# A transformer block on one core: attention with row-tiled new-key products, its output turned once a sequence and stored one sequence later

## The chip, the core and the metric

One NeuronCore of a Trainium2 chip runs the whole program in one launch. The metric is device time in microseconds of that launch. Five engines work in parallel, each through its own instructions in order: TensorE (PE), VectorE (DVE), ScalarE (ACT), GpSimd (POOL) and SyncE (SP, which here only issues DMAs). They meet only at semaphores.

## The reference, cut to what matters

Input: x of 64 sequences x 32 tokens x 512. Per sequence b the attention layer computes

```
q, k, v = x Wq', x Wk', x Wv'            # 32 / 8 / 8 heads of 128
q, k    = rope(rmsnorm(q)), rope(rmsnorm(k))
K = [k_cache[block_table[b]] (512 keys), k (32 new keys)]; V the same
scores = q K' / sqrt(128), cached keys >= seqlen[b] masked
o = softmax(scores) V                     # 4 query heads share one K/V head
x = x + o Wo'
```

Three small adapter layers (base weight plus low-rank pair chosen by sequence) follow. The change is almost all in the softmax-attention part.

## The kernel before, in words

Three functions run one after the other, with a barrier of all engines between them: `project` (q, k, v for all tokens, to DRAM), `attend` (attention, output o to DRAM) and `finish` (Wo and the adapters).

`attend` works in units: one unit is one sequence and one K/V head, 8 units a sequence, 512 units in all. The 128 rows of a unit are its 4 query heads x 32 tokens. Every engine runs the same list of steps n, and in step n works on units n, n-1, n-3 and so on, each at its lag:

- SP, once a sequence (`sequence(b)`, L680): `load_keys` of sequence b+1, when the last unit of sequence b-1 has been split (kq_lo_ready): the queries, the new keys and 16 pages of cached keys, 18 DMAs; in every second sequence `fetch_pages`, which loads 32 registers with page numbers; then `load_new_v`, 4 DMAs of the new values of b+1, when sequence b-1 is done; then the store of the second half of o. The store of the first half sits after the 12th page. In the first 8 sequences pages come from DRAM, and one DMA of 1 MB a sequence (L692) brings the key cache into SBUF; from then on pages are copied inside SBUF.
- ACT (L796): copies turned probabilities out of PSUM (n-5, L780), exponentials (n-3, L773), copies a finished half of o out (n-8, L794), rounds keys and queries to fp32r (n, L764).
- DVE (L858): 1/sum (n-4), adds the mask and takes the maximum (`mask_scores`, n-3, L836), multiplies the probabilities by 1/sum (n-4, L850 and L855), takes the rest of the fp32r split (`split_low`, n-1, L826).
- PE (L942): scores of unit n, six matmuls of 272 columns (L883 to L885), in two pairs of PSUM banks used in turn, so that the scores of n wait for the mask of n-2; four transposes of unit n-2 (L899); four products with V of unit n-3 (L923, two instructions each); and per group of 4 heads four products with the new values (L937, `weigh_new`), split over two steps.
- POOL: the mask of the next sequence, then four indirect gathers of V rows (L746), when the sequence two before is done.

The products with the new values use 128 rows of contraction: the four heads' probabilities lie in four bands of 32 rows, and the matrix of new values holds zeros outside a head's band. A half of o leaves PSUM already as (dimension, head x token), so nothing is turned.

The buffer `oT` has one place for each half of a sequence: its writer waits for `o_stored[half]`, which counts the stores that have landed.

Of the kernel before, what the change touches and what calls it, by code (L numbers as in the profile page):

```python
# [20 lines left out]
I32 = mybir.dt.int32  # L21
# [63 lines left out]
class Early:  # L85


    def __init__(self, nc, ctx):
        def sb(name, shape, dt=F32):
            return ctx.enter_context(nc.sbuf_tensor("e_" + name, shape, dt))  # L90

        self.first_keys = sb("first_keys", [P, (NPP + 1 + REP) * HK * PSIZE])
        self.first_blocks = self.first_keys[:, :].rearrange("d (j h s) -> d j h s", h=HK, s=PSIZE)
        self.seqlen_i = sb("seqlen_i", [P, BATCH], I32)
        self.vrow = sb("vrow", [P, BATCH * CACHED // P], I32)
        self.row_in_page = sb("row_in_page", [P, 1])
        self.kq_loaded = [ctx.enter_context(nc.semaphore(f"e_kq_loaded{par}")) for par in range(2)]
        self.loaded = ctx.enter_context(nc.semaphore("e_loaded"))


def project(nc, ps, a, scratch, early):

    with ExitStack() as ctx:
# [24 lines left out]
        page_numbers = sb("page_numbers", [1, NPP], I32)  # L128
# [71 lines left out]
        def _(sp):  # L200
# [35 lines left out]
            def load_first_pages():  # L236

                sp.wait_ge(sin_done, 1)
                sp.wait_ge(pages_loaded, 16)
                sp.load(page, page_numbers[0:1, :])  # L240
                for j in range(NPP):
                    at = sp.snap(page[j], min_val=0, max_val=PAGES - 1)
                    sp.dma_start(early.first_blocks[:, j, :, :], a["k_cacheT"][:, bass.ds(at, 1), :, :])\
                      .then_inc(early.kq_loaded[0], 16)
# [9 lines left out]
            def body(pair, kind):  # L254
                for n in range(PAIR):
# [13 lines left out]
                    if kind == 1 and n == PAIR - 1:  # L269
                        load_first_pages()  # L270
# [3 lines left out]
            sp.dma_start(page_numbers[:, :], a["block_table"][:, 0:NPP]).then_inc(pages_loaded, 16)  # L274
# [5 lines left out]
        def _(pool):  # L280
# [7 lines left out]
            pool.dma_start(early.row_in_page[:, :], a["row_in_page"]).then_inc(early.loaded, 16)  # L288
            pool.memset(minus_half[:, :], -0.5).then_inc(exponent_ready, 1)
# [84 lines left out]
        def _(dve):  # L374
# [64 lines left out]
            dve.sem_inc(sin_done, 1)  # L439

# [96 lines left out]
def attend(nc, ps, a, scratch, early):  # L537


    with ExitStack() as ctx:  # L540
# [7 lines left out]
        KEY_TILES = CACHED // P + 1  # L548
        BLOCKS = NPP + 1 + REP
        HALF_HEADS = HK // 2  # L550
        HALF = HALF_HEADS * D
        GATHERS = KEY_TILES - 1
        HALVES = HK // HALF_HEADS
        SLOTS = 4
        HALF_KEYS = KEYS // 2
        SETUP_STEPS = 2


        OUT_BANK = 6

        def turn_bank(n, new=False):
            return 4 + (n + n // HALF_HEADS + new) % 2
# [6 lines left out]
        v = sb("v", [P, 2, KEY_TILES, HK * D])  # L569
        key_pos = sb("key_pos", [P, KEYS])  # L570
        mask = sb("mask", [P, 2, KEYS])
        seqlen = sb("seqlen", [P, BATCH])
# [3 lines left out]
        scores = sb("scores", [P, 2, KEYS])  # L576
# [3 lines left out]
        sums = sb("sums", [P, 4])  # L580
        rsum = sb("rsum", [P, 4])
        probsT = sb("probsT", [P, 2, GATHERS, P])
        probsT_new = sb("probsT_new", [P, 2, P])
        oT = sb("oT", [P, HALVES, HALF_HEADS * REP * SEQ])
        block_table = sb("block_table", [1, NPP * (BATCH + 2)], I32)
        ident = sb("ident", [P, P])
# [9 lines left out]
        ident_ready = sem("ident_ready")  # L596
        key_pos_ready = sem("key_pos_ready")
        zeroed = sem("zeroed")
        setup_done = sem("setup_done")
# [12 lines left out]
        group_done = sem("group_done")  # L612
        rsum_ready = sem("rsum_ready")
        probs_scaled = sem("probs_scaled")
        new_scaled = sem("new_scaled")
# [23 lines left out]
        def _(sp):  # L639
# [6 lines left out]
            def load_keys(b, par, side, source):  # L646
# [14 lines left out]
            def load_new_v(b, par):  # L661

                wait(sp, group_done, HALVES * (b - 1))
                src = scratch["v"][bass.ds(SEQ * b, SEQ), :].rearrange("s (f h d) -> h s f d", f=HALVES, h=HALF_HEADS)
                for h in range(HALF_HEADS):
                    rows = slice(SEQ * h, SEQ * h + SEQ)
                    sp.dma_start(v[rows, par, GATHERS, :].rearrange("s (f c) -> s f c", f=HALVES)
                                 [:, :, D * h:D * h + D], src[h]).then_inc(v_new_loaded[par], 16)
# [11 lines left out]
            def sequence(b, par, source, cache_part=None):  # L680
# [3 lines left out]
                if is_number(b, BATCH - 1):  # L684
                    store(b - 1, 0)
# [7 lines left out]
                if not is_number(b, 0):  # L693
                    store(b - 1, 1)


            sp.dma_start(block_table[:, :], a["block_table"]).then_inc(block_table_loaded, 16)
            sp.wait_ge(block_table_loaded, 16)
            sp.wait_ge(zeroed, 1)
            load_new_v(0, 0)  # L700
            fetch_pages(1)
            load_new_v(1, 1)
            load_keys(1, 1, 0, a["k_cacheT"])
# [8 lines left out]
            for half in range(HALVES):  # L712
                store(BATCH - 1, half)
# [4 lines left out]
        def _(pool):  # L718
            pool.iota(key_pos[:, 0:CACHED], pattern=[[1, CACHED]], base=0, channel_multiplier=0,
                      allow_small_or_imprecise_dtypes=True).then_inc(key_pos_ready, 1)  # L720
            pool.memset(key_pos[:, CACHED:KEYS], -1.0).then_inc(key_pos_ready, 1)
            build_identity(pool, ident, ident_ready)
            pool.wait_ge(setup_done, SETUP_STEPS)

            def gather(i, par):

                b = 2 * i + par
                if not isinstance(b, int):
                    b = pool.snap(b)
# [690 lines left out]
```

## Time and profile before

| | |
|---|---|
| median of 3 runs | 2372.01 us (2366.86 to 2372.67) |
| profiled execution | 2373.53 us, span 2371.7 us, granted clock 0.989 |
| PE busy / PEld | 2302.1 us (97%) / 2074.2 us |
| DVE / ACT / POOL busy | 1744.9 us (74%) / 1647.8 us (69%) / 845.4 us (36%) |
| project, attend, finish | about 0 to 543, 543 to 1773, 1773 to 2372 us |

PE seems busy almost everywhere. The ends of matmuls are modelled, so busy time alone doesn't say that PE runs at its peak; the distances between the starts of the same instruction in successive units do.

### The profile page before, as it was taken

The numbers are of one execution on the slowest core, as the hardware profiler recorded it, in microseconds if no ns is written. First come the engines' busy times: TensorE is split into PE (matmuls) and PEld (weight loads), VectorE is DVE, ScalarE is ACT, GpSimd is POOL, SyncE is SP. The second block draws the span as 40 slices with busy tenths as digits, with TensorE's granted clock in tenths as the row PEclk, the third lists the DMA queues.
The fourth block names the chain that finished last, engine by engine and source line by source line (L and its number), as shares of the span: only waits on it lengthen the run. The fifth ranks groups of instructions, "written<-read, shape, count | busy, mean of one in ns | idle before, by whom it ended". The sixth has DMA issues, their size and how long they took to land. (4 is left out here: it accounts for less than half of the span.)

```text
span 2371.7 us, 53973 instructions
## 1 busy us (share of the span) xinstructions
PE 2302.1 (97%) x15264; PEld 2074.2 (87%) x15264; DVE 1744.9 (74%) x3870; ACT 1647.8 (69%) x4614; POOL 845.4 (36%) x823
## 2 busy tenths in 40 slices
PE   8999999997998999999999999999987999999998
PEld 7887888886998999999999999999985777777776
DVE  5798999965997999999999999999976222222222
ACT  4887888855997999999999999999975222222221
POOL 0332333313332333333333333333324444444443
PEclk9999999998999999999999999999999999999999
DMA  5334434446997888988989888888857333333331
GB/s 201 90 116 134 134 115 118 131 137 224 350 351 258 292 303 296 300 283 292 298 297 301 291 287 294 296 302 296 297 171 239 107 93 99 98 97 98 96 94 62
DMA packets 422143, 494.26 MB, mean 208 GB/s; under 512 B 39557, under 2 KB 342709, under 8 KB 419640
## 3 DMA queue, kind: packets, MB, share of 16 engines
q1 hardware_dynamic: 376312, 346.16, 44.4%
q0 software_dynamic: 45760, 147.31, 18.9%
q8 instruction: 25, 0.41, 0.1%
q14 instruction: 46, 0.38, 0.1%
HBM read 289.90 MB, written 88.08 MB: 159 GB/s over the span
## 5 line engine op out<-in xcount | busy, mean ns | idle before, releaser
L923 PE MATMUL banks<-a_probsT,a_v 128*128 128x128 f32 x4096 | 544.4, 276 | 15.4 <-ACT a_probsT L780 11.2
L923 PEld LDWEIGHTS banks<-a_probsT,a_v 128*128 128x128 f32 x4096 | 500.0, 192 | 16.5 <-issue 7.8
L746 POOL DMA_INDIRECT a_v<-in_v_rows,a_vrow_now x256 | 266.5, 1041 | 598.5 <-PE banks L937 536.4
L836 DVE CUSTOM_DVE_ANT_0 a_scores<-banks,a_mask 128x544 f32<-128x544 f32 x512 | 369.3, 721 | 80.3 <-PE banks L885 60.8
L773 ACT ACTIVATE a_probs<-a_scores,a_nmax 128x544 f32<-128x544 f32 x512 | 387.1, 756 | 7.8 <-DVE a_nmax L836 5.7
L780 ACT COPY a_probsT<-banks 128x512 f32<-128x512 f32 x512 | 301.5, 589 | 115.6 <-PE banks L899 115.6
L883 PE MATMUL banks<-a_kqhi 128*128 128x272 f32 x1024 | 338.6, 331 | 8.3 <-DVE a_kqlo L826 8.3
L529 PE MATMUL banks<-p_wh,p_xh 128*128 128x512 f32 x768 | 300.8, 392 | 13.1 <-DVE p_wl L390 7.5
L899 PE MATMUL banks<-a_ident,a_probs 128*128 128x128 f32 x2048 | 307.4, 273 | 0.8 <-DVE a_probs L850 0.8
L1135 POOL DMA_INDIRECT f_down<-in_down,f_down_now x192 | 217.4, 1132 | 243.4 <-PE banks L1316 198.0
L529 PE MATMUL banks<-p_wh,p_xl 128*128 128x512 f32 x768 | 300.5, 391 | 0.0
L529 PE MATMUL banks<-p_wl,p_xh 128*128 128x512 f32 x768 | 300.2, 391 | 0.0
L885 PE MATMUL banks<-a_kqhi,a_kqlo 128*128 128x272 f32 x1024 | 296.7, 290 | 0.0
L884 PE MATMUL banks<-a_kqlo,a_kqhi 128*128 128x272 f32 x1024 | 296.5, 290 | 0.0
L298 POOL TENSOR_TENSOR p_rinv<-p_mean_sq,p_minus_half 128x8 f32<-128x8 f32 x80 | 134.4, 1680 | 362.2 <-DVE p_mean_sq L446 362.2
L850 DVE TENSOR_SCALAR a_probs<-a_probs,a_rsum 128x512 f32<-128x512 f32 x512 | 250.6, 489 | 0.0
L1274 PE MATMUL banks<-f_woh,f_oh 128*128 128x512 f32 x512 | 226.6, 443 | 23.2 <-DVE f_wol L1242 21.5
L899 PEld LDWEIGHTS banks<-a_ident,a_probs 128*128 128x128 f32 x2048 | 244.8, 140 | 1.2 <-DVE a_probs L850 1.2
L826 DVE TENSOR_TENSOR a_kqlo<-a_kqraw,a_kqhi 128x672 fp32r<-128x672 f32 x256 | 218.7, 854 | 12.5 <-ACT a_kqhi L764 12.5
L340 ACT ACTIVATE p_xstage<-banks 128x128 f32<-128x128 f32 x640 | 174.7, 321 | 76.0 <-PE banks L529 74.6
L1152 ACT CAST f_oh<-f_o_raw 128x512 fp32r<-128x512 f32 x128 | 79.7, 622 | 212.3 <-PE banks L1274 204.1
L826 DVE TENSOR_TENSOR a_kqlo<-e_first_keys,a_kqhi 128x672 fp32r<-128x672 f32 x256 | 217.6, 850 | 0.0
(122 smaller groups left out, 4735.0 us busy)
## 6 DMA issues: line engine op xcount, KB each, us to landing
a_kqraw<-a_kcache SPq DMA_DIRECT2D x448, 128.0 KB
e_first_keys<-a_kcache SPq DMA_DIRECT2D x432, 128.0 KB
q_scratch<-p_xstage SPq DMA_DIRECT2D x128, 256.0 KB, 2.8
o_scratch<-a_oT SPq DMA_DIRECT2D x128, 256.0 KB, 5.8
f_o_raw<-o_scratch SPq DMA_DIRECT2D x128, 256.0 KB, 2.9
e_first_keys<-q_scratch SPq DMA_DIRECT2D x32, 512.0 KB
a_kqraw<-q_scratch SPq DMA_DIRECT2D x32, 512.0 KB
p_wraw<-in_w_all SPq DMA_DIRECT2D x11, 1024.0 KB, 5.7
```

Source lines behind the costliest of these rows:

```text
L529: last = pe.matmul(ps[:, n % BANKS, :], x_part[:, t // X_TILES, kt, cols], w_part[:, c, kt, :], start=(kt == 0 and x_part is xh and w_part ...
L746: pool.indirect_dma_start(v[:, par, j, :], None, a["v_rows"], bass.IndirectOffsetOnAxis(ap=vrow_now[:, par, j:j + 1], axis=0))\
L773: act.activation(probs[:, n % SLOTS, :], scores[:, par, :], ACT.Exp, bias=nmax[:, par:par + 1], scale=-1.0, accum_out=sums[:, n % 4:n % 4 ...
L780: act.copy(probsT[:, par, :, :].rearrange("k j q -> k (j q)"), ps[:, turn_bank(n), :])\
L826: dve.tensor_tensor(kqlo[:, n % RING, :].rearrange("d (j s) -> d j s", s=PSIZE), kqraw[par][:, :, n % HK, :], kqhi[:, n % RING, :].bitcast ...
L836: dve.tensor_tensor_reduce(scores[:, par, :].rearrange("q (a k) -> q a k", a=2), ps[:, 2 * par:2 * par + 2, 0:HALF_KEYS], mask[:, (n // HK ...
L850: dve.tensor_scalar(probs[:, n % SLOTS, 0:CACHED], probs[:, n % SLOTS, 0:CACHED], rsum[:, n % 4:n % 4 + 1], None, ALU.mult).then_inc(probs ...
L883: pe.matmul(out, kqhi[:, slot, q_cols], kqhi[:, slot, keys], start=True, stop=False)
L884: pe.matmul(out, kqhi[:, slot, q_cols], kqlo[:, slot, keys], start=False, stop=False)
L885: last = pe.matmul(out, kqlo[:, slot, q_cols], kqhi[:, slot, keys], start=False, stop=True)
L899: last = pe.transpose(ps[:, turn_bank(n), P * j:P * j + P], probs[:, n % SLOTS, P * j:P * j + P], ident[:, :])
L923: last = pe.matmul(ps[:, OUT_BANK + half, P * place:P * place + P], v[:, b_par, j, D * (n % HK):D * (n % HK) + D], probsT[:, par, j, :], s ...
```

## The change

In `attend`:

- The multiplication of the probabilities by 1/sum is gone. Exponentials are written in place over the masked scores, in 8 slots. Once a group DVE gathers the four heads' new-key probabilities and inverts four sums (`gather_new`).
- Stationary and moving operand of the products with V are exchanged, so o has the tokens and query heads in its rows. o takes 4 banks (4 to 7); the scores keep only one pair of banks (0, 1), so the scores of n wait for the mask of n-1.
- The products with the new values contract 32 rows each, head h in rows 32h to 32h+31, with output in bank 4+h. All 8 of a sequence come together after its last unit. The zeros aren't needed any more.
- Once a sequence DVE multiplies o by 1/sum out of PSUM (two instructions of 512 columns, lags 7 and 8) and turns it in blocks of 32 x 32 (two of 512 columns, lags 9 and 11), into `oT`. ACT's two copies out of PSUM go. The rows of woT are permuted to match.
- Both stores of a sequence come one sequence later; the first half's store sits after the 8th page.
- POOL's V gathers wait for pv_done in the place of group_done.
- At the start, the first gathers wait for nothing but the row numbers, which are computed in `project`, as are identity and key positions; SP loads the second sequence's keys first.

In `project`: the 16 pages of the first sequence go out one each after units 16 to 31 of pair 1, not all 16 after unit 31.

```diff
 def sequence(b, par, source, cache_part=None):
     if not is_number(b, 0, BATCH - 1):
         load_keys(b + 1, 1 - par, par, source)
...
-    if not is_number(b, 0):
-        store(b - 1, 1)
+    if not is_number(b, 0, 1):
+        store(b - 2, 1)
...
 # load_keys, inside the loop over 16 pages
-    if j == 3 * NPP // 4 and not is_number(b, 0, 1):
-        store(b - 2, 0)
+    if j == NPP // 2 and not is_number(b, 0, 1, 2):
+        store(b - 3, 0)
...
+def normalize(i, n, side):
+    b, places = 2 * i + n // HK, slice(2 * side, 2 * side + 2)
+    dve.wait_ge(seq_done, b + 1)
+    dve.wait_ge(rsum_ready, HALVES * (b + 1))
+    wait(dve, oT_ready, HALVES * b)
+    dve.tensor_tensor(o_out[:, :, places, :].rearrange("q f h d -> q h f d"),
+                      ps[:, OUT_BANK + 2 * side:OUT_BANK + 2 * side + 2, 0:HALVES * D]
+                      .rearrange("q h (f d) -> q h f d", f=HALVES),
+                      rsum[:, :, places].rearrange("q f h -> q h f").unsqueeze(3)
+                      .to_broadcast([P, 2, HALVES, D]), ALU.mult).then_inc(normalized, 1)
+
+def turn_out(i, n, half):
+    b = 2 * i + n // HK
+    dve.wait_ge(normalized, 2 * (b + 1))
+    wait(dve, o_stored[half], 16 * b)
+    dve.transpose(oT[:, half, :], o_out[:, half, :, :].rearrange("q h d -> q (h d)")).then_inc(oT_ready, 1)
...
 # DVE step
-    if there(i, n - 4):
-        invert_sum(i, n - 4)
+    for lag, part in ((OUT_LAG, normalize), (TURN_LAG, turn_out)):      # (7, 8), (9, 11)
+        for k, late in enumerate(lag):
+            if (n - late) % HK == HK - 1 and there(i, n - late):
+                part(i, n - late, k)
     if there(i, n - 3):
         mask_scores(i, n - 3)
-    if there(i, n - 4):
-        scale(i, n - 4)
     if there(i, n - 1):
         split_low(i, n - 1)
+    if last_of_group(n - 4) and there(i, n - 4):
+        gather_new(i, n - 4)
...
 # PE: score
-    wait(pe, scores_masked, u - 1)
+    wait(pe, scores_masked, u)
...
+def weigh_new(i, n):
+    for half in range(HALVES):
+        pe.wait_ge(probsT_new_ready, HALVES * b + half + 1)
+        for h in range(HALF_HEADS):
+            rows = slice(SEQ * h, SEQ * h + SEQ)
+            last = pe.matmul(ps[:, OUT_BANK + h, out_cols(half)], probsT_new[rows, half, :],
+                             v_new[rows, b_par, half, :], start=False, stop=(half == HALVES - 1))
+    last.then_inc(seq_done, 1)
...
 # project, SP
-    if kind == 1 and n == PAIR - 1:
-        load_first_pages()
+    if kind == 1 and n >= TILES:
+        load_first_page(n - TILES)
```

## Rows read from the trace of the kernel before

**Rows 1.** Busy time by stretch: PE, PEld, DVE, ACT, POOL, PE clock, DMA share, GB/s.
```profile
590.00:705.00 115.00, 115.00 (x999) 115.00 (x998) 107.65 (x297) 104.77 (x223) 42.05 (x46) 1.00 0.99 350
740.00:1740.00 1000.00, 1000.00 (x8667) 1000.00 (x8666) 933.88 (x2569) 908.50 (x1925) 358.32 (x373) 1.00 0.87 293
```

**Rows 2.** Timeline of PE in steady attention: start us, duration us, instruction.
```profile
1101.79 0.37 PE L883 MATMUL banks<-a_kqhi 128*128 128x272 f32 x1
1103.88 0.38 PE L883 MATMUL banks<-a_kqhi 128*128 128x272 f32 x1
1106.07 0.37 PE L883 MATMUL banks<-a_kqhi 128*128 128x272 f32 x1
1108.60 0.37 PE L883 MATMUL banks<-a_kqhi 128*128 128x272 f32 x1
1111.13 0.37 PE L883 MATMUL banks<-a_kqhi 128*128 128x272 f32 x1
```

**Rows 3.** Timeline from scores to mask, and the split on DVE.
```profile
1102.50 0.29 PE L885 MATMUL banks<-a_kqhi,a_kqlo 128*128 128x272 f32 x1
1103.02 0.72 DVE L836 CUSTOM_DVE_ANT_0 a_scores<-banks,a_mask 128x544 f32<-128x544 f32 x1 [0.42 <-PE banks L885]
1103.66 0.08 DVE L836 DVE_READ_ACCUMULATOR2_ANT a_nmax<- 128x1 f32 x1
...
1106.29 0.85 DVE L826 TENSOR_TENSOR a_kqlo<-e_first_keys,a_kqhi 128x672 fp32r<-128x672 f32 x1
```

**Rows 4.** Timeline of SP's DMA issues, a sequence with fetch_pages, then one without.
```profile
1107.33 0.35 SPq L649 DMA_DIRECT2D e_first_keys<-q_scratch  x1
...
1125.73 0.37 SPq L674 DMA_DIRECT2D o_scratch<-a_oT  x1
1126.81 0.35 SPq L649 DMA_DIRECT2D a_kqraw<-q_scratch  x1
...
1575.48 0.35 SPq L649 DMA_DIRECT2D a_kqraw<-q_scratch  x1
...
1591.57 0.38 SPq L674 DMA_DIRECT2D o_scratch<-a_oT  x1
1593.45 0.35 SPq L649 DMA_DIRECT2D e_first_keys<-q_scratch  x1
```

**Rows 5.** The stores of o, 740 to 1750 us: issue to landing.
```profile
DMA to landing us min/median/max: 4.4/5.8/6.6
```

**Rows 6.** The stores of o, 585 to 712 us: issue to landing.
```profile
DMA to landing us min/median/max: 8.7/10.3/11.2
```

**Rows 7.** A block transpose in project, 460 to 500 us, grouped by line.
```profile
L485 DVE STREAM_TRANSPOSE p_xstage<-p_rotated 128x1024 f32<-128x1024 f32 x7 | 8.6, 1234 | 0.0
```

**Rows 8.** Timeline of PE after an idle time in finish.
```profile
1792.54 0.47 PE L1274 MATMUL banks<-f_woh,f_oh 128*128 128x512 f32 x1 [2.54 <-DVE f_wol L1242]
...
1793.08 0.63 PE L1274 MATMUL banks<-f_wol,f_oh 128*128 128x512 f32 x1
```

**Rows 9.** The burst of first pages in project, and busy time behind it.
```profile
188.95 8.73 SPq L243 DMA_DIRECT2D e_first_keys<-in_k_cacheT  x16
...
205.00:220.00 15.00, 9.35 (x31) 7.22 (x30) 12.72 (x14) 11.44 (x65) 3.27 (x2) 0.77 0.37 108
```

**Rows 10.** Timeline of attend's start.
```profile
547.69 0.56 PE L883 MATMUL banks<-a_kqhi 128*128 128x272 f32 x1 [7.57 <-DVE a_kqlo L826]
...
549.37 1.08 POOL L746 DMA_INDIRECT a_v<-in_v_rows,a_vrow_now  x1 [1.02 <-issue]
...
554.47 0.59 SPq L649 DMA_DIRECT2D a_kqraw<-q_scratch  x1
...
573.48 0.75 ACT L764 CAST a_kqhi<-a_kqraw 128x672 fp32r<-128x672 f32 x1 [5.55 <-DMA a_kqraw<-in_k_cacheT]
```

**Rows 11.** Waits of SP's queue: total us, times, longest.
```profile
SPq L707 <- DMA a_kcache<-in_k_cacheT: 8.2, 1, 8.2
```

**Rows 12.** Timeline of attend's end.
```profile
1770.44 0.59 ACT L794 COPY a_oT<-banks 128x512 f32<-128x512 f32 x1 [2.09 <-PE banks L937]
```

More of the change, by code:

```diff
@@ L234, in _, with load_first_page @@
             page = [sp.alloc_register(f"first_page{j}") for j in range(NPP)]
[L236 to L244, printed above, removed]
+            def load_first_page(j):
+                if j == 0:
+                    sp.wait_ge(sin_done, 1)
+                    sp.wait_ge(pages_loaded, 16)
+                    sp.load(page, early.pages[0:1, 0:NPP])
+                at = sp.snap(page[j], min_val=0, max_val=PAGES - 1)
+                sp.dma_start(early.first_blocks[:, j, :, :], a["k_cacheT"][:, bass.ds(at, 1), :, :])\
+                  .then_inc(early.kq_loaded[0], 16)
             def load_first_heads():
@@ L595, in attend @@
         dve_passed = sem("dve_passed")
[L596 to L599, printed above, removed]
         now_ready = sem("now_ready")
@@ L692, in sequence @@
                     sp.dma_start(kcache[:, pages, :, :], a["k_cacheT"][:, pages, :, :]).then_inc(kcache_loaded, 16)
-                if not is_number(b, 0):
-                    store(b - 1, 1)
+                if not is_number(b, 0, 1):
+                    store(b - 2, 1)
             sp.dma_start(block_table[:, :], a["block_table"]).then_inc(block_table_loaded, 16)
+            sp.load(page, early.pages[0:1, NPP:3 * NPP])
+            load_keys(1, 1, 0, a["k_cacheT"])
+            load_new_v(0, 0)
+            load_new_v(1, 1)
             sp.wait_ge(block_table_loaded, 16)
[L699 to L703, printed above, removed]
             for b in range(CACHE_PARTS):
@@ L711, in _ @@
             sequence(BATCH - 1, 1, kcache)
-            for half in range(HALVES):
-                store(BATCH - 1, half)
+            for b in (BATCH - 2, BATCH - 1):
+                for half in range(HALVES):
+                    store(b, half)
             for half in range(HALVES):
@@ L718, in _, with fetch_values, make_mask @@
         def _(pool):
[L719 to L723, printed above, removed]
+            pool.wait_ge(early.key_pos_ready, 2)
+            pool.wait_ge(early.rows_ready, 2)
+            def fetch_values(par, rows):
+                for j in range(GATHERS):
+                    pool.indirect_dma_start(
+                        v[:, par, j, :], None, a["v_rows"],
+                        bass.IndirectOffsetOnAxis(ap=rows[:, j:j + 1], axis=0)).then_inc(v_loaded[par][j], 16)
+            def make_mask(par, lengths):
+                pool.tensor_scalar(mask[:, par, :], key_pos[:, :], lengths, MASKED, ALU.is_ge, ALU.mult)\
+                    .then_inc(mask_ready, 1)
             def gather(i, par):
-                b = 2 * i + par
-                if not isinstance(b, int):
-                    b = pool.snap(b)
+                b = pool.snap(2 * i + par)
                 for j in range(GATHERS):
```

222 lines of the change are left out of this document (105 added, 117 removed).

## The prediction, made before the changed kernel was run

> **What bounds the kernel now.** I read the stages first (busy time by stretch), then the timeline of one sequence in steady attention, then SP's queue and the stores' landing, because the change moves a wait onto the stores. All of attention shows PE busy in every microsecond at the full clock, DVE at 93% and the DMA engines at 0.87, in the cache-filling part 0.99 at 350 GB/s [rows 1]. That PE really is the bound shows in the distances between first score matmuls: 2.09, 2.19, 2.53, 2.53 us, 9.34 for four units and so 18.68 for a sequence, the same whatever DVE and ACT did [rows 2]. The units of 2.53 us hold four products with the new values: 0.44 us each time, 4 times a sequence, 1.76 us. The unit of 2.19 holds the transpose of the new probabilities, 0.10.
>
> SP is the second one to watch. Its queue starts a sequence 0.19 us after DVE has split the last unit (1106.29 + 0.85 = 1107.14, then 1107.33) [rows 3, 4]. It issues the second-half store 18.40 us later in a sequence with fetch_pages and 16.09 in one without; a pair of sequences takes 19.48 + 17.97 = 37.45 us there [rows 4]. So SP is busy nearly all the period, and that store comes at its very end.
>
> **The parts, in the order of their size.**
>
> *The store and the wait in front of the mask.* Let T be the time when the last unit of sequence b-1 has been split (end of DVE's step 8b). The store of the second half that SP issues in this pass is now that of b-2. DVE's turn_out of the second half of b-1 must wait for it to land, because oT has one place. With lag 11 it stands at the head of step 8(b-1)+18 = 8b+10, so nine DVE steps after T: one sequence and one unit. In the kernel before, ACT's copy with this wait stood 15 steps after the pass began, and here 9. Without stalls these nine steps take 18.1 us (below) + 2.09 = 20.2. The store is issued at T + 0.19 + 18.40 = 18.6 with fetch_pages and at 16.3 without [rows 3, 4], and lands 4.4 to 6.6 us later, median 5.8 [rows 5]. I take 4.4, the fastest: the gathers now leave on pv_done, over one unit earlier, so less of them is in flight beside the store. The store lands at T + 23.0 and T + 20.7. With fetch_pages DVE stands still for 2.8 us, and queued behind it are the mask of unit 8b+7 and the split of 8b+9; PE waits for that mask, since the scores of 8b+8 now use the same banks. In sequences without fetch_pages it is 0.5 us and overtaken by the other.
>
> How long a pair of sequences then takes: after the landing come the turn (half of a 1.23 us transpose of 1024 columns, 0.6) [rows 7]; the mask to its accumulator's end, 0.72, and 0.06 to PE; five more units on PE, four of 2.09 and one of 2.19 + 0.96 (the 0.96 below), 11.5; from first score matmul to mask 1.23 (1103.02 - 1101.79), and mask and split 0.64 + 0.85 [rows 2, 3], which is 15.6; 0.3 for DVE's other new parts makes 15.9. The next T but one is at 0.19 + 18.40 + 4.4 + 15.9 = 38.9 us. PE's idle time in it, 38.9 - 36.2 = 2.7 us, is one piece, and a piece of 2.54 us in finish was followed by matmuls at 0.63 us for 0.39, half clock, for 3 us [rows 8], which costs 1.6. I take half of it, since 2.7 is so near to the only short piece seen: 39.7 against 37.36 (twice 18.68). From sequence 9 on there are 27 such pairs: +63 us. Bounds: landing 2.8 (a queue with nothing beside it; below every store of these rows) and no clock loss give 37.3, so nothing lost; landing 5.8 and 1.6 give 41.9, +123.
>
> *Cache filling.* There stores land after 8.7 to 11.2 us [rows 6]. With 8.7 a pair takes 0.19 + 18.40 + 8.7 + 15.9 = 43.2 against 37.4, three pairs, +17; a slower pace empties the DMA engines and shortens the landing. I take +10 (0 to +20).
>
> *What PE and DVE gain without that wait.* Eight new-value products a sequence, of 32 rows each, in four row bands and four banks. If neighbours in different bands overlap, each head's second instruction runs beside the next head's first: 5 times instead of 8 times some 0.107 us a half, so 0.96 a sequence for 1.76. Bounds: 0.44 (all four together) and 1.76 (none). A sequence is then 18.68 - 0.80 = 17.88.
> The Trainium skill ("TensorE: Matmul & The Clock Gate", Part 3, the mechanism) has matmuls in different row groups run at the same time; no row here shows a row-tiled matmul. The Trainium skill ("TensorEngine Tiling (Array Packing)", Tiling Modes, key properties) also says that changing the tiling mode drains TensorE, which speaks against a short burst of such products between full ones; that is the third rival.
> The single pair of score banks makes a loop: first score matmul to mask 1.23 us, 0.72 mask, 0.06 to PE, 2.01 us against PE's 2.09 [rows 2, 3]. Two more waits ahead of the mask may add 0 to 0.13. It fits, by a hair. DVE has mask 0.64 and split 0.77 of 2.09, so one part of 0.6 (a half of a 1.23 us operation) fits in a unit's gap of 0.67; where gather_new and a turn meet, 0.2 is late. 18.1 a sequence, 36.2 a pair. DVE's scaling of probabilities (three operations a unit) and ACT's two copies a sequence go beside PE: 0 by themselves; without that cover the copies' 0.59 us would count. ACT, busy 91% before [rows 1], stays below PE.
>
> *project.* The 16 pages issued in one piece of 8.73 us hold the next weights and stores back; in 205 to 220 us PE is busy 9.35 of 15 us, 5.65 idle, at a mean clock of 0.77, which is up to 0.23 x 15 = 3.4 more [rows 9]. I take 8.5 of these 9.1, since the slow stretch lies right behind the gap. One page a unit (2.8 us) leaves no such burst. So -8.5 (0 if the 1 MB load of weights were the cause alone). Identity, positions and the two DVE operations lie there under PE's work: 0.
>
> *The start of attend.* PE starts at 547.69 after DVE's set-up and a memset, now 2.7 earlier; the first gather left at 549.37, now about 543.4, 6 earlier; the second sequence's keys were issued from 554.47 and let ACT go on at 573.48, now issued 11 earlier [rows 10]. The last one ends latest: -11, between -6 (DMA engines full) and -14.
> *The wait for the cache*, 8.2 us [rows 11], shifts with the new values' wait one unit earlier and a slower pace: -3 (-8 to +2).
> *The end.* ACT's 0.59 us copy was all that followed the last product [rows 12]; now two multiplications and a turn or two of 0.6 each and two stores: +2.3 (1 to 4).
>
> **Sum**, against the profiled execution of 2373.5 us (span 2371.7; 1.5 above the median of 2372.0): 2373.5 + 63 + 10 - 8.5 - 11 - 3 + 2.3 = 2426. Its own range, from the bounds: 2365 to 2490.
>
> **Rivals.**
> 1. *The store lands in time; PE is the bound.* For it: the store needs only land within 20.2 us of T, and 16.3 + 3.9 would in every second sequence; issue times may shrink. Against: 18.6 + any landing of rows 5 is over. It decides at a landing of 1.6 us with fetch_pages. Then 64 x 0.6 = 38 less, no filling cost: 2373.5 - 38 - 8.5 - 11 + 2.3 = 2318. This is the faster side.
> 2. *The loop of scores and mask is too long.* Each new DVE part delays the mask in full: four of 0.6 and two of 0.3, 3.0 a sequence over 18.1 is 21.1, +2.4 x 64 = 154, less 17: 2510. Against it: DVE's gap of 0.67.
> 3. *The row bands don't overlap.* New-value products stay 1.76; the pair is 0.8 longer, 27 x 0.8 = 22: 2448. For: no row shows overlap. By the rule of the Trainium skill on mode changes (Tiling Modes, page above) this would be the outcome or worse.
>
> **Chances.** Forecast 0.53, rival 1 0.24, rival 2 0.07, rival 3 0.16. Changes of 0.3%, 7 us, are what a measurement can tell. Faster by more: rival 1 and the lowest edge of the forecast, 0.28. Same: 0.06, inside the low part of the forecast. Slower: 0.66. The range for all is 2318 to 2480; with forecast and third rival alone it would be 2365 to 2480.
>
> **What would show it.** In the changed profile DVE's STREAM_TRANSPOSE into a_oT must show idle time released by the DMA o_scratch<-a_oT, once in two sequences, near 2.7 us, and PE idle behind the mask at the same places, with the granted clock under 1.00. The starts of SP's first DMA of a sequence would come in pairs of 39 to 41 us. If instead pairs are 36 to 37 and PE shows no gaps, rival 1 holds. The distances of score matmuls give the row bands (a unit of 3.1 us with all new-value products, or 3.9) and the loop (2.09, or more in every unit). Near 205 us PE must have no gap, and the second sequence's first cast of keys must come near 562 us instead of 573.5. The forecast is wrong if the first store's wait, and not the second's, is the late one, or if SP's issue times shrink.

## The result

| | before | after |
|---|---|---|
| median | 2372.3 us (2366.9 to 2372.7, 4 runs) | 2451.2 us (2445.2 to 2456.8, 4 runs) |
| profiled execution, span | 2373.5 us, 2371.7 us | 2445.5 us, 2443.7 us |
| granted clock | 0.989 | 0.982 |

The ratio is 1.0336, 95% interval 1.0308 to 1.0364: the changed kernel is 79 us slower. 2426 us was predicted, between 2318 and 2480. The two profiled spans, which the text below compares, lie 72.0 us apart.

The waits of the changed kernel are to be read first (engine, line, who released it: us in total, times, longest):

```profile
ACT a_probs L782 <- DVE a_nmax L833: 103.6, 112, 4.7
DVE a_oT L868 <- DMA o_scratch<-a_oT: 94.6, 57, 4.8
PE banks L901 <- DVE a_nmax L833: 82.1, 58, 4.5
```

L868 is `turn_out` on DVE, L833 the mask, L901 the first score matmul of a unit. The three lines are one chain: DVE waits for a store to land, the mask stands behind that wait on DVE, and PE and ACT wait for the mask. No such line of PE was there in the kernel before, where PE was never idle in steady attention [rows 1]. The same chain in time (start us, duration, engine, line; idle time and its releaser in brackets), PE's and DVE's timelines together:

```profile
1107.24 0.73 PE L947 MATMUL banks<-a_v_new,a_probsT_new 32*128 32x128 f32 x16
1107.90 0.39 PE L901 MATMUL banks<-a_kqhi 128*128 128x272 f32 x1
...
1116.81 0.36 PE L901 MATMUL banks<-a_kqhi 128*128 128x272 f32 x1
1119.03 0.71 DVE L868 STREAM_TRANSPOSE a_oT<-a_o_out 128x512 f32<-128x512 f32 x1 [1.59 <-DMA o_scratch<-a_oT]
1119.66 0.68 DVE L833 CUSTOM_DVE_ANT_0 a_probs<-banks,a_mask 128x544 f32<-128x544 f32 x1
1120.51 0.37 PE L901 MATMUL banks<-a_kqhi 128*128 128x272 f32 x1 [1.37 <-DVE a_nmax L833]
...
1138.30 0.71 DVE L868 STREAM_TRANSPOSE a_oT<-a_o_out 128x512 f32<-128x512 f32 x1 [0.94 <-DMA o_scratch<-a_oT]
```

The unit that begins at 1116.81 takes 3.70 us instead of 2.1 to 2.3. DVE waits at two such places in a pair of sequences here, 1.59 and 0.94 us, not at one. The rows answer to [rows 2, 3]. The busy times by stretch answer to [rows 1, 9]; columns as there:

```profile
205.00:220.00 15.00, 15.00 (x68) 12.39 (x67) 14.24 (x16) 12.55 (x66) 4.86 (x3) 1.00 0.27 74
580.00:720.00 140.00, 119.94 (x989) 116.67 (x988) 91.08 (x195) 100.14 (x208) 41.67 (x42) 0.94 0.81 284
760.00:1720.00 960.00, 907.39 (x7848) 874.45 (x7847) 723.64 (x1551) 800.98 (x1649) 334.00 (x337) 0.99 0.83 279
```

The gap in project is gone (first line); while the cache is filled PE lacks 20 us of 140, and in steady attention 53 of 960. Where the 72.0 us are is read from the first score matmul of every second sequence (the differences are taken before rounding):

| stretch | before | after | difference | predicted |
|---|---|---|---|---|
| start to first score matmul | 547.7 | 537.5 | -10.2 | |
| first pair of sequences | 48.6 | 45.8 | -2.8 | with the line above -19.5 |
| three pairs, cache filling | 112.2 | 141.2 | +29.0 | +10 |
| the pair with the wait for the cache | 47.4 | 41.0 | -6.3 | -3 |
| 26 pairs, steady | 972.3 | 1031.7 | +59.5 | +60.8 (of +63 for 27 pairs) |
| last pair to the end of the span | 643.5 | 646.4 | +2.9 | +4.6 (the 27th pair and the end) |

The starts on which the table rests, in the changed kernel's timeline of PE:

```profile
537.51 0.56 PE L901 MATMUL banks<-a_kqhi 128*128 128x272 f32 x1 [5.01 <-DVE a_kqlo L822]
...
583.33 0.37 PE L901 MATMUL banks<-a_kqhi 128*128 128x272 f32 x1
...
724.50 0.36 PE L901 MATMUL banks<-a_kqhi 128*128 128x272 f32 x1 [2.78 <-DVE a_nmax L833]
...
765.54 0.37 PE L901 MATMUL banks<-a_kqhi 128*128 128x272 f32 x1 [0.25 <-DVE a_nmax L833]
...
1797.27 0.37 PE L901 MATMUL banks<-a_kqhi 128*128 128x272 f32 x1 [1.63 <-DVE a_nmax L833]
```

and in the kernel before:

```profile
596.31 0.37 PE L883 MATMUL banks<-a_kqhi 128*128 128x272 f32 x1
...
708.50 0.37 PE L883 MATMUL banks<-a_kqhi 128*128 128x272 f32 x1
...
755.88 0.37 PE L883 MATMUL banks<-a_kqhi 128*128 128x272 f32 x1
...
1728.16 0.37 PE L883 MATMUL banks<-a_kqhi 128*128 128x272 f32 x1
```

A steady pair takes (1797.27 - 765.54) / 26 = 39.68 us, where 39.7 was forecast. The kernel before needed 37.40.

### The profile page after: what moved, and what is told of

Read it like the earlier page. It is cut to its first block and busy times, and to the rows that moved or that the text cites. A ratio compares the mean times of both kernels' runs of the same rounds, so it can differ in the third digit from the quotient of the medians.

```text
span 2443.7 us, 52906 instructions
## 1 busy us (share of the span) xinstructions
PE 2307.7 (94%) x15264; PEld 2039.3 (83%) x15264; DVE 1581.3 (65%) x2845; ACT 1616.7 (66%) x4486; POOL 853.0 (35%) x819
## 5 line engine op out<-in xcount | busy, mean ns | idle before, releaser
L934 PE MATMUL banks<-a_v,a_probsT 128*128 128x128 f32 x4096 | 551.0, 278 | 0.0
L934 PEld LDWEIGHTS banks<-a_v,a_probsT 128*128 128x128 f32 x4096 | 507.9, 195 | 0.1
L833 DVE CUSTOM_DVE_ANT_0 a_probs<-banks,a_mask 128x544 f32<-128x544 f32 x512 | 367.3, 717 | 207.9 <-PE banks L903 159.3
L782 ACT ACTIVATE a_probs<-a_probs,a_nmax 128x544 f32<-128x544 f32 x512 | 386.2, 754 | 110.2 <-DVE a_nmax L833 103.6
L901 PE MATMUL banks<-a_kqhi 128*128 128x272 f32 x1024 | 341.2, 333 | 90.3 <-DVE a_nmax L833 82.1
L737 POOL DMA_INDIRECT a_v<-in_v_rows,a_vrow_now x248 | 251.7, 1015 | 395.8 <-PE banks L934 337.1
L913 PE MATMUL banks<-e_ident,a_probs 128*128 128x128 f32 x2048 | 312.9, 276 | 5.2 <-ACT a_probsT_new L797 5.2
L743 POOL TENSOR_SCALAR a_mask<-e_key_pos,a_seqlen_now 128x544 f32<-128x544 f32 x62 | 157.0, 2532 | 436.6 <-DVE a_nmax L833 436.6
L901 PEld LDWEIGHTS banks<-a_kqhi 128*128 128x128 f32 x1024 | 195.9, 191 | 125.2 <-issue 113.9
L913 PEld LDWEIGHTS banks<-e_ident,a_probs 128*128 128x128 f32 x2048 | 247.9, 142 | 5.4 <-issue 5.4
```

What stands on the lines that cost most here:

```text
L737: pool.indirect_dma_start(v[:, par, j, :], None, a["v_rows"], bass.IndirectOffsetOnAxis(ap=rows[:, j:j + 1], axis=0)).then_inc(v_loaded[pa ...
L782: act.activation(probs[:, n % SLOTS, :], probs[:, n % SLOTS, :], ACT.Exp, bias=nmax[:, par:par + 1], scale=-1.0, accum_out=sums[:, n % SLO ...
L833: dve.tensor_tensor_reduce(probs[:, n % SLOTS, :].rearrange("q (a k) -> q a k", a=2), ps[:, 0:2, 0:HALF_KEYS], mask[:, (n // HK) % 2, :].r ...
L901: pe.matmul(out, kqhi[:, slot, q_cols], kqhi[:, slot, keys], start=True, stop=False)
L913: last = pe.transpose(ps[:, turn_bank(n), P * j:P * j + P], probs[:, n % SLOTS, P * j:P * j + P], ident[:, :])
L934: last = pe.matmul(ps[:, OUT_BANK + n % HALF_HEADS, out_cols(half)], probsT[:, par, j, :], v[:, b_par, j, D * (n % HK):D * (n % HK) + D], ...
```

## The experiments

Eleven kernels ran, each timed beside the kernel before on the same chip, in which that had medians of 2373.0 (e1 to e4), 2371.6 (e5 to e8) and 2374.7 us (e9 to e11). Line numbers are each kernel's own. All differences are taken from medians; a ratio is to the kernel before.

**First question: is it the store?** e1, e2 and e3 take the wait away in three ways, e4 does the page spread alone.

e1 gives the second half two places, used in turn:

```
- oT = sb("oT", [P, HALVES, ...])
+ oT = sb("oT", [P, HALVES + 1, ...])
  # turn_out and store: place half becomes
+ half + half * parity              # parity of the sequence
  # SP, once at the start, so that turn_out waits for the store two sequences back
+ sp.sem_inc(o_stored[1], 16)
```

> The changed kernel with a second place in oT for the second half (the first half keeps one), so that its turn waits for the store of the sequence two before. Nothing else moves. Theory A (what the new wait costs is the time until the store has landed, in front of the mask): the idle time of STREAM_TRANSPOSE behind o_scratch<-a_oT falls from 94.6 us to under 15, pairs of sequences from 39.6 us to about 37, and the time from 2451 to 2340 to 2365. Theory B (the loop between the single pair of score banks and the mask is too long, and the wait only fills time that PE would lose anyway): the idle time behind the store goes, but PE waits as long for the mask by name of another releaser, pairs stay over 39 us and the time over 2425.

Measured 2342.4 us (2341.5 to 2344.9), ratio 0.9872 (0.9856 to 0.9889): 109 us less than the changed kernel, and faster than the kernel before. In its trace the three lines have become these:

```profile
PE banks L902 <- DVE a_nmax L834: 3.3, 4, 1.1
DVE a_oT L869 <- DMA o_scratch<-a_oT: 0.8, 1, 0.8
```

The store theory holds. A pair of sequences takes 36.97 us in steady attention (737.51 to 1698.66 in 26 pairs), and 37.0 while the cache fills, so the store was all of the loss in both stretches: the pairs are even a little shorter than the 37.40 of the kernel before.

e2 keeps one place and moves the store of the second half ahead in SP's queue:

```
  # sequence(b), after load_keys
+ if not is_number(b, 0, 1):
+     store(b - 2, 1)
  ... fetch_pages, load_new_v, the part of the cache
- if not is_number(b, 0, 1):
-     store(b - 2, 1)
```

> The changed kernel with one line moved on SP: the store of the second half goes out right after the 16 pages, ahead of fetch_pages and the four DMAs of the new values. It is then issued some 12.7 us after SP's first DMA of the sequence, not 16.1 or 18.4, and lands (3.7 us in the changed profile) some 3 us before the turn wants its place. Theory A: as with two places, 2335 to 2370, pairs of about 37 us. Theory B: within 10 us of 2451. A third view, that SP's whole issue time is the bound and not its order, gives no gain either, since SP issues the same DMAs.

Measured 2356.1 us (2353.0 to 2359.5), ratio 0.9936 (0.9920 to 0.9953). The wait for the store is nearly gone, but another one has come:

```profile
DVE a_kqlo L822 <- ACT a_kqhi L774: 17.4, 12, 5.5
ACT a_kqhi L774 <- DMA a_kqraw<-a_kcache: 16.4, 10, 5.9
...
DVE a_oT L868 <- DMA o_scratch<-a_oT: 3.0, 7, 0.8
```

e2 lacks 13.7 us to e1. ACT waits ten times for pages of keys, 16.4 us; one of these waits, 5.9 us, is in e1 as well, and the other nine, 10.5 us, lie in steady attention. There a pair takes 37.30 us for 36.97 (737 to 1706 us, 26 pairs), which is 8.7 us. So part of the gain in one transfer comes back as a loss in another. Why the pages come later with this order, no run shows.

e3 turns the second half two steps later: `TURN_LAG = (9, 11)` becomes `(9, 13)`.

> The changed kernel with TURN_LAG (9, 13) for (9, 11): the second half is turned two units later, so the store has 4.2 us more. Theory A: the wait nearly goes, but the turn now follows gather_new directly, which costs 0.2 to 0.3 us a sequence: 2345 to 2385. Theory B: same time as the changed kernel or slower.

Measured 2349.3 us (2347.2 to 2350.3), ratio 0.9904 (0.9888 to 0.9921). Two steps more in one lag are worth 102 us; two waits at the turn are left, 2.3 us together.

e4 is the kernel before with one page a unit in project:

```
- if kind == 1 and n == PAIR - 1:
-     load_first_pages()
+ if kind == 1 and n >= TILES:
+     load_first_page(n - TILES)
```

> The kernel before with one part of the change alone: the first sequence's 16 pages go out one after each of 16 units, not in one burst. The prediction's step gives -8.5 us, so 2361 to 2366, with PE busy through 205 to 220 us. If the 1 MB load of weights made that gap, no gain.

Measured 2362.6 us (2362.6 to 2366.0), ratio 0.9957 (0.9943 to 0.9971), so 10.4 us less. Its first score matmul starts at 540.41, 7.3 us before that of the kernel before [rows 10].

**Second question: does the wait cost because of its length, or because of where it stands?** e8 is the changed kernel with one place for each half. Only the order on DVE is another:

```
  normalize, where its step has come
- turn_out, where its step has come
  mask_scores(i, n - 3)
  split_low(i, n - 1)
+ turn_out, where its step has come
  gather_new, where its step has come
```

> The changed kernel (2451 us), with one place for each half as it is there, and only the order on DVE of e7: the turn, with its wait for the store, stands behind the mask and the split of its step. The wait itself stays, 1 to 1.6 us a sequence, and starts some 1.5 us later by the order. Theory: the wait costs because it stands ahead of the mask; behind the split it has used up most of its length before it begins, and only what is left reaches the next mask: 2340 to 2390 us. Rival: DVE is late by the whole wait wherever it stands, as everything behind it on DVE waits too: 2430 to 2450 us.

Measured 2352.7 us (2349.1 to 2356.8), ratio 0.9916 (0.9901 to 0.9930): 98 of the 109 us come back without any further place. The waits that are left:

```profile
DVE a_oT L868 <- DMA o_scratch<-a_oT: 15.9, 12, 2.8
PE banks L904 <- DVE a_nmax L833: 15.7, 14, 2.6
```

Behind the mask and the split the turn comes some 1.5 us later, when most stores have landed. Where a store is late all the same, PE pays for most of it. Six of DVE's twelve waits, 11.6 of 15.9 us, stand in the cache-filling part, where the stores need longest, and PE's waits for the mask there are 10.3 us. The three pairs of that part take 122.7 us in e8 and 111.0 in e1, the steady pairs 37.04 and 36.97. So in steady attention the other order takes nearly the whole cost away, and what e8 lacks to e1 lies in the filling of the cache.

e7 makes the same edit in e1, where no store is late:

> The kernel of e1 (2342.4 us), with the two turns of a sequence's output on DVE issued behind the masking and the split of their step instead of ahead of the masking. In e1's trace one of the two turns stands directly behind the gathering of the new probabilities and its reciprocal, and the mask behind it starts about 0.4 us later than it could. Theory: what stands between a unit's last score product and its mask is paid in full: the turns go into DVE's idle time behind the split (0.5 to 0.9 us in a unit), 0.3 to 0.5 us in each of 64 sequences come back: 2310 to 2325 us. Rival: the delay was hidden, or the turn behind the split delays the gathering and the next mask just as much: 2342 us, within 0.3 per cent.

Measured 2341.9 us (2338.8 to 2342.7), ratio 0.9870 (0.9855 to 0.9885), the same as e1. One unit of a pair of sequences falls from 2.25 to 2.10 us, and another rises from 2.34 to 2.45 (medians of 20 pairs). The expectation was wrong: moving 0.6 us of DVE's work about in a unit gains nothing here.

**Third question: why does a sequence without any stall take 18.5 us and not 18.1?** In e1's timeline a mask starts 0.51 to 0.83 us behind the start of the last score matmul, and the next scores follow 0.88 us after that in most units. Here is the latest of them (0.83):

```profile
1107.23 2.54 POOL L744 TENSOR_SCALAR a_mask<-e_key_pos,a_seqlen_now 128x544 f32<-128x544 f32 x1 [5.83 <-DVE a_nmax L834]
1107.88 0.29 PE L904 MATMUL banks<-a_kqhi,a_kqlo 128*128 128x272 f32 x1
1108.71 0.72 DVE L834 CUSTOM_DVE_ANT_0 a_probs<-banks,a_mask 128x544 f32<-128x544 f32 x1 [0.91 <-PE banks L914]
1109.59 0.37 PE L902 MATMUL banks<-a_kqhi 128*128 128x272 f32 x1
```

POOL works on the next mask just then, which was my first suspicion. e6 cuts its work to a stump, which leaves most of the masking out:

```
- pool.tensor_scalar(mask[:, par, :], key_pos[:, :], ...)
+ pool.tensor_scalar(mask[:, par, 0:16], key_pos[:, 0:16], ...)
```

> The kernel of e1 (2342.4 us), but from the third sequence on POOL renews only the first 16 of the 544 columns of the mask, so most of the masking of a sequence is left out; everything else is done. Theory: the POOL mask (2.54 us, 2.17 us in the kernel before) and the first score masking of the sequence on DVE run at the same time and slow each other or make DVE's instruction start late (0.2 to 0.3 us between the last score product and the mask beyond the usual 0.59 us), on the path of every sequence: 0.2 to 0.3 us in 62 sequences, 2324 to 2330 us. Rival: the late start is made up within the unit, as the next score products are not delayed by it: 2342 us, within 0.3 per cent.

Measured 2343.9 us (2343.6 to 2345.3), ratio 0.9882 (0.9867 to 0.9897), so no gain. In its trace:

```profile
1108.04 0.78 POOL L756 TENSOR_SCALAR a_mask<-e_key_pos,a_seqlen_now 128x16 f32<-128x16 f32 x1 [5.85 <-DVE a_nmax L835]
...
1108.68 0.29 PE L905 MATMUL banks<-a_kqhi,a_kqlo 128*128 128x272 f32 x1
1109.51 0.72 DVE L835 CUSTOM_DVE_ANT_0 a_probs<-banks,a_mask 128x544 f32<-128x544 f32 x1 [0.90 <-PE banks L915]
```

POOL is through at 1108.82, the mask starts at 1109.51, and the distance is 0.83 us again. It isn't the length of POOL's work.

e9 shortens the list of waits ahead of the mask instead. What another wait implies already is left out:

```
- (qk_done, u + 1), (mask_ready, ...), (probs_ready, u - 1),
- (probs_turned, u - SLOTS + 1), (new_gathered, ...)
+ (qk_done, u + 1), (probs_ready, u - 1)
+ if n % HK == 0:          (mask_ready, ...)
+ if n % HALF_HEADS == 0:  (new_gathered, ...)
```

> The kernel of e1 (2342.4 us), with fewer waits ahead of DVE's masking: five there, two or three here (the one for the turned probabilities goes, as the scores come behind them on PE; the one for the mask stands only in the first unit of a sequence, the one for the gathered probabilities only in the first of four). In e1's trace the mask starts 0.51 to 0.83 us behind the start of the last score product, the next scores start 0.88 us behind that, and PE has a unit's other work done by then: units of 2.10 to 2.41 us, 18.47 us a sequence. Theory: the loop scores, mask, scores sets the pace because the score banks are single, and each wait in the list adds to it: most masks start at 0.51, units fall to 2.10, 0.3 to 0.7 us a sequence: 2297 to 2325 us. Rival: the late starts come from other work on DVE or POOL and not from the waits: 2342 us, within 0.3 per cent.

Measured 2325.6 us (2324.5 to 2327.1), ratio 0.9794 (0.9780 to 0.9807), 16.8 us less than e1 and the best version with e11. Waits that another one implies did cost something. A wait here is the instruction with the register arithmetic for its count, and no run separates the two. From the start of the last score matmul to the mask it is 0.61 us in the mean in e1 and 0.56 in e9 (some 400 masks of steady attention each), and the longest distances fall from 0.83 to 0.73, but for one of 0.99; in both kernels the most common value is 0.51 to 0.52. A stretch of its timeline of PE, with one mask of DVE:

```profile
1101.58 0.36 PE L905 MATMUL banks<-a_kqhi 128*128 128x272 f32 x1
...
1102.80 0.72 DVE L837 CUSTOM_DVE_ANT_0 a_probs<-banks,a_mask 128x544 f32<-128x544 f32 x1 [0.37 <-PE banks L907]
1102.85 1.06 PE L938 MATMUL banks<-a_v,a_probsT 128*128 128x128 f32 x8
1103.68 0.37 PE L905 MATMUL banks<-a_kqhi 128*128 128x272 f32 x1
...
1105.06 1.06 PE L938 MATMUL banks<-a_v,a_probsT 128*128 128x128 f32 x8
1106.05 0.73 PE L951 MATMUL banks<-a_v_new,a_probsT_new 32*128 32x128 f32 x16
1106.71 0.39 PE L905 MATMUL banks<-a_kqhi 128*128 128x272 f32 x1
```

Half of the units take 2.10 to 2.13 us now, three of the eight 2.19 to 2.25, and the one with the new values 3.02; a pair takes 36.3 us. The Trainium skill ("Perfetto Trace Analysis", Identifying Dependency Chains) says that an instruction waiting on several engines may have semaphore instructions of their own put ahead of it. The trace doesn't show such instructions, but the time fits: 0.26 us a sequence for the 21 waits that went (16.8 us in 64 sequences).

e11 gives the negative maxima four places, so that `probs_ready` goes from the list too.

> The kernel of e9, and the negative maxima get four places instead of two, so that the mask waits for the score products alone (beside the mask itself and the gathering where they are new). Theory of e9: one wait less again: the same as e9 or up to 0.1 us in each of eight units better, 2270 to 2320 us, until PE's own work (about 2.09 us a unit, 3.0 us in the one with the new values) is the bound. Rival: no difference from e1, 2342 us, within 0.3 per cent; or from e9, if that one has taken the whole of it.

Measured 2324.7 us (2323.4 to 2328.0), ratio 0.9793 (0.9779 to 0.9807), no difference from e9. Its masks start 0.48 us behind the last score matmul instead of 0.51, but the next scores then come after 0.88 to 0.90 instead of 0.88.

**Fourth question: do the row bands overlap?** The first fence shows 16 instructions in 0.66 us (1107.24 to 1107.90), for 1.76 before [rows 2]. e5 makes neighbours share a band, in e1, and waits once for both halves of the new probabilities instead of once for each:

```
- for half in range(HALVES):
-     pe.wait_ge(probsT_new_ready, HALVES * b + half + 1)
-     for h in range(HALF_HEADS):
+ pe.wait_ge(probsT_new_ready, HALVES * b + HALVES)
+ for h in range(HALF_HEADS):
+     for half in range(HALVES):
```

> The kernel of e1 (2342.4 us), and the eight products with the new values are issued head by head, so that the two halves of a head, which lie in the same band of 32 rows, are neighbours; in e1 four products of four different bands stand next to each other. Theory: the 16 instructions need 0.66 us only because neighbours lie in different bands. Then pairs of one band go one after another, and the 16 take 0.9 to 1.76 us (1.76 is what the full-height products of the kernel before took in the same place), which is 0.25 to 1.1 us on PE's path in each of 64 sequences: 2358 to 2412 us. Rival: such short products are cheap however they are ordered, the row bands having nothing to do with it: 0.66 us again and 2342 us, within 0.3 per cent.

Measured 2348.9 us (2344.9 to 2353.0), ratio 0.9898 (0.9881 to 0.9914). The 16 take 0.67 us (1117.37 to 1118.04), and 0.01 us in 64 sequences is 0.6 of the 6.5 us over e1. In its trace the unit behind the burst takes 2.18 and 2.25 us in the mean, for 2.13 in e1. The intervals of the two ratios overlap; whether there is a difference, and from what, stays open. Taken alone, e5 would speak for the rival, by which such products are short by themselves. e10 leaves no band to overlap with; the products of three heads in four are then taken with the wrong rows:

```
- rows = slice(SEQ * h, SEQ * h + SEQ)
+ rows = slice(0, SEQ)
```

> The kernel of e1 (2342.4 us), with all eight products of the new values taken from rows 0 to 31 of their operands, so one band of rows does all of them; the products for three of four heads are therefore taken with the wrong rows. e5 showed 0.67 us for the 16 instructions when neighbours share a band, against 0.66. Theory: different bands work at the same time, and looking ahead over a few instructions is enough for e5: with one band there is nothing to overlap, 1.5 to 1.9 us for the 16 (1.76 at full height before), plus 0.85 to 1.2 us in 64 sequences, 2397 to 2420 us. Rival: a product over 32 rows is short by itself, bands or not: 0.66 us and 2342 us.

Measured 2425.3 us (2424.1 to 2426.5), ratio 1.0212 (1.0198 to 1.0226), 82.9 us over e1. PE's timeline:

```profile
1109.19 2.05 PE L948 MATMUL banks<-a_v_new,a_probsT_new 32*128 32x128 f32 x16
1111.16 0.40 PE L902 MATMUL banks<-a_kqhi 128*128 128x272 f32 x1
```

The same 16 instructions take 1.97 us in one band and 0.66 us in four, 1.31 us a sequence and 84 us in 64. So the bands do work at the same time, and a few instructions of one band in a row (e5) don't prevent it. The Trainium skill ("TensorE: Matmul & The Clock Gate", Part 3, the mechanism) says that matmuls in different row groups run concurrently; e10 agrees, with a factor of 3.0.

## Why the prediction came out as it did

**The store's wait: right in kind, its number by luck.** The named wait stands where it was named, the mask and PE wait behind it, and the steady pair is 39.68 us for 39.7. e1, e2, e3 and e8 each take most of it away and each come out below the kernel before. Rival 1 (the store lands in time) fell with the first fence. In e1 and e9, where the store does land in time, its 2318 us would have been near: 2342 and 2326.

**What the 39.7 is made of was not right.** Its terms were off in both directions, and that the sum agrees to 0.02 us is luck.
- The stall-free pair was taken as 36.2; e1 shows 36.97. The loop of one pair of score banks was put at 2.01 us plus 0 to 0.13 for waits; measured are 2.10 at least, and 2.15 to 2.41 in about half of e1's units. From first score matmul to mask it is 1.22 us in e9's rows (1101.58 to 1102.80), 1.23 as predicted, but from there to the next scores 0.88 (to 1103.68), where I had put 0.72 + 0.06.
- The wait was thought to be one piece of 2.8 us, in the sequences with `fetch_pages` only, the 0.5 of the others being overtaken by it. It is two (1.59 and 0.94 in the fence above; 57 waits in 62 sequences). SP's queue and the stores (L662 is the load of the queries with which SP begins a sequence, L686 the store; the first sequence is one with `fetch_pages`):

```profile
1096.35 0.35 SPq L662 DMA_DIRECT2D e_first_keys<-q_scratch  x1
...
1114.15 0.37 SPq L686 DMA_DIRECT2D o_scratch<-a_oT  x1
1115.37 0.35 SPq L662 DMA_DIRECT2D a_kqraw<-q_scratch  x1
...
1131.62 0.37 SPq L686 DMA_DIRECT2D o_scratch<-a_oT  x1
```

With `fetch_pages` the store leaves 17.80 us after SP's first DMA and the turn follows 4.88 us later (1119.03); without, these are 16.25 and 6.68 (1138.30). Over steady attention the medians are 17.9 us to the issue and 5.2 from there to the landing with `fetch_pages`, 16.4 and 6.35 without. The prediction had 18.40 and 16.09, and 4.4 for both landings, so the landing was too short and the issue too long by nearly as much. The later a store without `fetch_pages` lands, the less is left for the next wait. DVE is ready for the turn 20.4 us after SP's first DMA plus what the turn before has waited: 1138.30 - 0.94 - 1115.37 = 21.99 = 20.40 + 1.59. So two neighbouring waits add up to the lateness of one store, 17.9 + 5.2 - 20.4 = 2.7 or 16.4 + 6.35 - 20.4 = 2.35, whether one is late or both, and the pair loses about as much as forecast.
- Half of 1.6 us was added for a lower clock after 2.7 us of idle time. Behind most of these idle times there is none: the matmul behind 1.37 us takes 0.37 us as all others do (1120.51 above). But at six places between 760 and 1760 us PE falls to the lower level of 1.2 GHz for 2 to 3.5 us, shortly after it has been idle for some 2 us; at one of them it was idle for 1.96 us up to 1200.18:

```profile
1200.00:1204.00 4.00, 3.82 (x19) 3.85 (x20) 2.54 (x8) 3.08 (x7) 2.54 (x1) 0.58 0.96 321
```

The granted clock is 0.57 to 0.58 over four such stretches of 4 us, 0.63 over a fifth and 0.72 over one of 6 us. As an estimate, 1 less the granted clock, times the length, gives 10 us in 26 pairs, 0.4 us a pair where 0.8 was taken. e1, without the idle times, has no such place. So of the 39.68 - 36.97 = 2.71 us of a pair 0.4 is the clock and some 2.3 go with the waits.

**Cache filling: the step that missed.** +10 was predicted, and +29.0 came. The sum had 43.2 us for a pair; it is 141.17 / 3 = 47.06. I had lowered 17 to 10 by the argument that a slower pace empties the DMA engines, which it hardly did. The landings, issue to landing of the stores, 590 to 720 us, then 740 to 1820 us:

```profile
DMA to landing us min/median/max: 5.6/9.1/10.4
...
DMA to landing us min/median/max: 2.0/3.7/6.7
```

These rows have the stores of both halves in them. The first half's land sooner (medians 6.2 and 2.5 us); the second half's, which the wait is for and which alone [rows 5] and [rows 6] show, take 9.1 to 10.4 us while the cache fills, where 8.7 was taken. And the store itself hangs on PE in this stretch. SP's, DVE's and PE's timelines together (L680 is `load_new_v`, L704 the part of the cache):

```profile
662.69 0.73 PE L947 MATMUL banks<-a_v_new,a_probsT_new 32*128 32x128 f32 x16
663.47 2.51 SPq L680 DMA_DIRECT2D a_v_new<-v_scratch  x4
666.02 0.58 SPq L704 DMA_DIRECT2D a_kcache<-in_k_cacheT  x1
666.65 0.43 SPq L686 DMA_DIRECT2D o_scratch<-a_oT  x1
...
676.78 0.71 DVE L868 STREAM_TRANSPOSE a_oT<-a_o_out 128x512 f32<-128x512 f32 x1 [3.90 <-DMA o_scratch<-a_oT]
678.26 0.45 PE L901 MATMUL banks<-a_kqhi 128*128 128x272 f32 x1 [3.68 <-DVE a_nmax L833]
```

`load_new_v` waits until PE has finished a sequence (663.42), the store stands behind it and behind the part of the cache, lands 10 us later, and the turn, the mask and PE wait for it. That is a loop through four engines, and DVE waits so in six sequences in a row. SP issues the store 19.5 to 20.5 us after its first DMA there, in five of the six, where 18.40 was put: SP's own waits, which the sum left out, come in here. The later issue (1.6 us) and the longer landing (1.3 us at 10.0) make 2.9 of the 3.9 us by which the 43.2 were too short; the rest lies in the clock and the loop of scores and mask, which no run separates. The clock does fall: the matmul behind 3.68 us of idle time takes 0.45 us for 0.37, that at 630.58 behind 4.07 us takes 0.55, and the granted clock is 0.94 in the stretch. The sum was short by 19 us in these spans (+72.0 for +52.8), and this term alone is short by 19; the errors of the others cancel.

**The new-value products: mechanism right, size off.** 0.96 us were taken for 16 instructions, between 0.44 and 1.76; they take 0.66 (all four bands overlap, and not only neighbours by pairs). The 0.96 doesn't follow from its own words either: five times 0.107 in each of two halves is 1.07. Rival 3 (no overlap) falls with e10. There is a price in front of them: from the first product with cached values to the next scores it is 0.83 us in e9 (1102.85 to 1103.68), to the row-tiled products 0.99 (1105.06 to 1106.05). The Trainium skill ("TensorEngine Tiling (Array Packing)", Tiling Modes, key properties) says that a change of the tiling mode drains TensorE; the trace agrees so far as part of these 0.16 us can be that drain. In the kernel before, full-height products with the new values come 0.89 to 0.90 us after the first with V and scores or transposes 0.81 to 0.82 (steady attention), so some 0.08 us stand there without any change of mode, and no run took the rest apart. With the 0.16 the burst costs 0.82 us for 1.76.

**The loop of scores and mask.** Rival 2 had DVE's new parts delay PE by 2.4 us a sequence. Measured are 36.97 / 2 - 18.1 = 0.4 us in e1, of which e9 gives back 0.3. So it is a small term, not the cause of the slowdown. In e9 loop and PE's own work seem to be level: a unit is 1.22 + 0.88 = 2.10 us around the loop, PE alone took 2.09 in the kernel before [rows 2], and one wait less in the loop brings nothing (e11).

**project.** -8.5 was predicted, e4 gives -10.4 (2362.6 for 2373.0), and PE's gap is gone in e4 and in the changed kernel. Right.

**The start of attend.** -11 was predicted. The second pair starts 13.0 us earlier than in the kernel before, and 7.0 us earlier than in e4 (583.33 for 590.36), which has the change in project alone: the term was too large, within its bounds of 6 and 14. The second sequence's keys were issued 9 us earlier than in e4 (538.12 for 547.20), but their 16 pages take 13.50 us to issue for 9.56, and ACT goes on only 5.3 us earlier (560.99 for 566.30).

```profile
539.18 13.50 SPq L671 DMA_DIRECT2D a_kqraw<-in_k_cacheT  x16
...
560.99 0.75 ACT L774 CAST a_kqhi<-a_kqraw 128x672 fp32r<-128x672 f32 x1 [6.61 <-DMA a_kqraw<-in_k_cacheT]
```

**The cache and the end.** -6.3 for -3, within the bounds. The last pair and the end are +2.9 for +4.6. The last pair has no wait for the store, as SP has no further keys to load ahead of it; from its first to its last scores it takes 34.54 us for 34.86 before. From there to the first matmul of `finish` it is 19.8 us for 19.6, although two multiplications and two turns now follow the last product: PE's own work behind the last scores is shorter (6.7 us for 7.3). The remaining 2.9 us lie in `finish`, and why is open.

## What to carry to other kernels

A wait costs what stands behind it on its engine. The same late store cost 109 us in front of the mask and 10 us behind it (e8 to e1), so put the parts with slack behind those that the bound engine waits for, before buying another buffer. Where an instruction is on the loop that sets the pace, strike every wait from its list that another one implies: 17 us here (e9). And when one latency is added to a schedule, work it out for each kind of iteration and each stage, with the waits of the queue that issues it, and take it from the transfers that are waited for; the sum here came out right in the steady part, where its errors cancelled, and three times too small while the cache was filled.

## What the runs showed of the hardware beyond what was expected

- Row-tiled fp32 products of 32 x 128 with 128 columns: 16 instructions take 0.66 us over four bands, 0.67 with neighbours in one band, 1.97 all in one band.
- Waits on semaphores long since reached, with the arithmetic for their counts, aren't free ahead of a DVE instruction: 21 of them fewer in a sequence give 16.8 us in 64 sequences (e9 to e1).
- A POOL instruction on 16 columns takes 0.78 us and one on 544 columns 2.54 us, and the DVE instruction beside them starts 0.83 us behind the last score matmul both times (e6, e1).
- 256 KB stores of one kernel land after 2.5 us or after 5.2 to 6.35 us in the median, by the place in SP's queue at which they are issued: amid the pages of keys, or behind the new values (changed kernel, steady attention).
